# Filler rows in front of the expert lists: eight plain transfers in place of 32 scatters, with a new step order on four engines

### Which function is being tuned?

```
x = x + gat(layernorm(x), adj)          # 4 heads, masked softmax over neighbours
z = layernorm(x)
z = z + causal_attention(rmsnorm(z))    # 4 heads, 2 key/value heads, rope
f = rmsnorm(z)
p = softmax(f @ router.T);  the two best of 8 experts, renormalised -> weights
x = x + z + sum_e weights[:, e] * ((silu(f @ w1[e].T) * (f @ w3[e].T)) @ w2[e].T)
```

### What was edited?

The rows in front are no longer tokens. One tile `padx` (128 rows of zeros) carries the row number 2^20, which is beyond the output's 16384 rows, and SP writes it in front of each of the eight lists by a plain transfer, between the loads of the weights `w1`, `w3` and `w2` at the start. The 32 pads and their five DVE instructions are gone. The scatters of the last two windows (16 of 264) get a bounds check, which skips rows beyond the output. Beside that, the step lists of PE, DVE, ACT and SP are in another order; POOL's list is as before. Other moves that are spoken of below: on PE `T.yT` now stands ahead of `F.t.6`, and `T.f` behind `E.t.1`; on DVE `T.yT` stands ahead of `A.hN`, `E.u.1` ahead of `T.ms` and `E.d.0` ahead of `T.f`; on ACT `A.o2.2` stands ahead of `A.s2.3`; on SP `E.l.6` stands behind the load of the next group and the store of `bs`. Of the tables the diff shows the end of DVE's list and SP's.

```diff
-SKIP = float(2 ** 20)
+SKIP = 2 ** 20
...
-        G.p1.2 E.u.2 A.s2.0 E.g.2 E.d.1 E.x.3 T.lg E.u.3 E.g.3 E.x.4 T.rank A.s2.1 E.u.4 E.d.2 E.g.4 G.p1.3 E.x.5 A.s2.2 E.d.3 N.nx E.u.5
-        T.tab E.x.6 A.s2.3 G.ot E.g.5 E.d.4 A.rb E.u.6 M.na E.g.6 E.d.5""".split(),
...
+        G.p1.2 E.u.2 A.s2.0 E.x.3 E.g.2 E.d.1 T.lg E.u.3 E.d.2 E.g.3 E.x.4 T.rank A.s2.1 E.u.4 E.g.4 G.p1.3 E.x.5 A.s2.2 E.d.3 T.tab N.nx
+        E.u.5 A.s2.3 E.x.6 G.ot E.d.4 E.g.5 A.rb E.u.6 M.na E.g.6 E.d.5""".split(),
...
-        F.l.7 E.l.0 E.l.1 E.l.2 E.l.3 E.l.4 E.l.5 E.l.6 N.nx T.f""".split(),
+        F.l.7 E.l.0 E.l.1 E.l.2 E.l.3 E.l.4 E.l.5 N.nx T.f E.l.6""".split(),
...
                     if isinstance(n, int) and n == 1:
-
+                        sp.wait_ge(S["ready"], 2)
                         sp.dma_start(w1_s[:], w1).then_inc(S["ld_w"], 16)
                         sp.dma_start(w3_s[:], w3).then_inc(S["ld_w"], 16)
+                        for e in range(NE):
+                            sp.dma_start(by_tile[e * REGION], padx[:]).then_inc(S["padsc"], 16)
...
-                        sp.wait_ge(S["padsc"], 16 * NE * GB)
+                        sp.wait_ge(S["padsc"], 16 * NE)
...
-            pool.iota(padx[:, :, C].bitcast(I32), pattern=[[L, GB]], base=0,
-                      channel_multiplier=1).then_inc(S["ready"], 1)
+            pool.iota(padx[:, C:C + 1].bitcast(I32), pattern=[[0, 1]], base=SKIP,
+                      channel_multiplier=0).then_inc(S["ready"], 1)
...
-                    if t < NE // 2:
-                        if i == 0:
-                            pool.wait_ge(S["pad"], 5)
-                        j, e = i % GB, 2 * t + i // GB
-                        pool.indirect_dma_start(routed, bass.IndirectOffsetOnAxis(padi[:, j, e:e + 1], 0), padx[:, j, :], None,
-                                                bounds_check=NE * REGION * L - 1, oob_is_err=False).then_inc(S["padsc"], 16)
...
+                    bound = dict(bounds_check=TOK - 1, oob_is_err=False) if is_last(w) else {}
                     pool.indirect_dma_start(out_rows, bass.IndirectOffsetOnAxis(xt[r][:, C:C + 1].bitcast(I32), 0),
-                                            ys[r][:], None, compute_op=ALU.add).then_inc(S["zs"], 16)
+                                            ys[r][:], None, compute_op=ALU.add, **bound).then_inc(S["zs"], 16)
```

More of the change, by code:

```diff
@@ L56 @@
     "pe": """
[L57 to L59 removed]
+        F.x.7 T.yT F.t.6 G.xn F.u.7 G.h F.d.6 A.hN G.p1.0 A.q E.x.0 F.t.7 T.wo E.u.0 F.d.7 G.o1.0 G.p1.1 E.x.1 A.k E.t.0 E.u.1 G.p1.2 E.x.2
+        E.d.0 G.v1.0 E.u.2 E.t.1 T.f A.s2.0 E.d.1 E.x.3 T.lg G.o1.1 E.t.2 E.u.3 A.s2.1 T.rank E.d.2 G.v1.1 E.x.4 A.o2.0 G.o1.2 E.u.4 G.p1.3
+        G.v1.2 A.v2.0 E.t.3 E.x.5 A.s2.2 E.d.3 A.o2.1 E.u.5 G.o1.3 E.t.4 A.s2.3 G.v1.3 A.v2.1 A.o2.2 E.x.6 G.ot E.d.4 A.v2.2 E.u.6 E.t.5
         A.o2.3 E.d.5 A.v2.3""".split(),
     "dve": """
[L62 to L64 removed]
+        G.xn F.x.7 T.yT A.hN F.d.6 F.u.7 F.g.7 G.p1.0 E.x.0 A.q E.u.0 F.d.7 E.g.0 T.wo E.x.1 G.p1.1 E.u.1 T.ms A.kk E.x.2 E.d.0 E.g.1 T.f
+        G.p1.2 E.u.2 A.s2.0 E.x.3 E.g.2 E.d.1 T.lg E.u.3 E.d.2 E.g.3 E.x.4 T.rank A.s2.1 E.u.4 E.g.4 G.p1.3 E.x.5 A.s2.2 E.d.3 T.tab N.nx
+        E.u.5 A.s2.3 E.x.6 G.ot E.d.4 E.g.5 A.rb E.u.6 M.na E.g.6 E.d.5""".split(),
     "act": """
[L66 to L68 removed]
+        G.xn F.u.7 F.t.6 G.h A.hN F.t.7 G.p1.0 E.u.0 A.v T.wo E.u.1 G.o1.0 E.t.0 G.p1.1 G.v1.0 A.kk E.u.2 E.t.1 T.f A.s2.0 E.t.2 E.u.3 T.lg
+        G.p1.2 G.o1.1 G.v1.1 A.o2.0 T.rank G.o1.2 E.u.4 A.s2.1 E.t.3 G.v1.2 A.v2.0 G.p1.3 A.s2.2 E.u.5 G.o1.3 A.o2.1 E.t.4 G.v1.3 A.v2.1
+        A.o2.2 A.s2.3 E.u.6 A.v2.2 E.t.5 A.o2.3 A.v2.3""".split(),
     "pool": """
@@ L85, in tables @@
     p = np.arange(128, dtype=np.float32)
-    small = np.zeros((128, NSMALL + 2 * GB * NE), np.float32)
+    small = np.zeros((128, NSMALL), np.float32)
     region = np.arange(NE) * REGION * L + L
@@ L92, in tables @@
     small[:, 3 * NE + 1:NSMALL] = np.tile(token - GB * L, (1, 2))
-    small[:, NSMALL:NSMALL + GB * NE] = (token[:, :, None] + region).reshape(128, -1)
-    small[:, NSMALL + GB * NE:] = np.tile(region - L, GB)
     e = np.arange(NE, dtype=np.float32)
@@ L131, in gnn_moe_block @@
         rope = sb("rope", [128, 2, QK])
-        small = sb("small", [128, NSMALL + 2 * GB * NE])
-        tok_reg = small[:, NSMALL:NSMALL + GB * NE].rearrange("p (b e) -> p b e", e=NE)
-        fore = small[:, NSMALL + GB * NE:].rearrange("p (b e) -> p b e", e=NE)
+        small = sb("small", [128, NSMALL])
         expno, region0, partno = small[:, 0:NE], small[:, NE:2 * NE], small[:, 2 * NE:2 * NE + 1]
@@ L192, in gnn_moe_block @@
         slot = two("slot", [L, 2 * GB], I32)
-        padx = sb("padx", [L, GB, ROW])
-        other, far, padi = sb("other", [L, GB, NE]), sb("far", [L, GB, NE]), sb("padi", [L, GB, NE], I32)
+        padx = sb("padx", [L, ROW])
         cnti, fulli = sb("cnti", [128, NE], I32), sb("fulli", [128, NE], I32)
@@ L221, in gnn_moe_block @@
         pT2_ps pT2 pv2 ri2 y yT_ps yT wo_ps x2 sq ve_t r3 fx fx1 fT_ps fT lg_ps route e8 onehot
-        rank_ps base bst0 bst1 sc0 sc1 pad padsc tabw table
+        rank_ps base bst0 bst1 sc0 sc1 padsc tabw table
         last xtr xT h1 h3 htr sg hg hu hsT yp ys
@@ L811, in route2 @@
                     link(dve.tensor_copy(slot[p][:], slotf[:]))
[L812 to L822, removed]
                 def pick(w, n, full, old, experts, tiles):
```

### Where does the old version spend its time?

How to read it: one execution, slowest core, us unless ns; L and a number is a source line. 1 busy time by engine, 2 the same in 40 slices (tenths; PEclk the granted TensorE clock), 3 DMA queues, 4 the chain that set the end, 5 groups by cost and what they waited for, 6 DMA issues and landing times. The chain is left out here.

```text
span 1783.3 us, 40791 instructions
## 1 busy us (share of the span) xinstructions
PE 1533.1 (86%) x10930; PEld 1134.7 (64%) x10930; DVE 1412.0 (79%) x4730; ACT 1059.8 (59%) x4091; POOL 943.3 (53%) x754
## 2 busy tenths in 40 slices
PE   3766887899999999999998999999999999987673
PEld 3444665677776767766676777677666667655452
DVE  3567767888888989988988898998988988865442
ACT  2465545666666666766666666666676666643221
POOL 1134466555556555665555555665555655555433
PEclk9788899999999999999999999999999999999897
DMA  4000121222222222222222222222222222222221
GB/s 129 8 23 28 37 41 31 47 48 47 48 48 50 49 42 41 48 46 45 47 49 48 46 48 49 49 49 43 41 47 44 47 46 49 39 38 45 41 33 18
DMA packets 141849, 79.07 MB, mean 44 GB/s; under 512 B 32984, under 2 KB 137116, under 8 KB 141373
## 3 DMA queue, kind: packets, MB, share of 16 engines
q0 software_dynamic: 47232, 34.92, 14.1%
q1 hardware_dynamic: 94397, 41.54, 9.3%
HBM read 33.13 MB, written 44.86 MB: 44 GB/s over the span
## 5 line engine op out<-in xcount | busy, mean ns | idle before, releaser
L430 POOL DMA_INDIRECT out<-ys,xt x264 | 429.1, 1625 | 506.0 <-DMA out<-ys,xt 288.9
L409 POOL DMA_INDIRECT routed<-fx,slot x256 | 257.0, 1004 | 190.7 <-DVE slot L811 112.4
L1107 PEld LDWEIGHTS bank<-w_s,hsT 128*128 128x128 f32 (+1 forms) x1584 | 205.3, 192 | 102.1 <-issue 93.2
L1107 PE MATMUL bank<-w_s,hsT 128*128 (+1 forms) x1584 | 229.7, 281 | 28.3 <-ACT hsT L571 23.5
L513 ACT ACTIVATE p<-ub,nm 128x128 f32<-128x128 f32 x512 | 198.6, 394 | 22.4 <-DVE nm L733 21.0
L1086 PE MATMUL bank<-w_s,xT 128*128 x528 | 201.4, 463 | 9.9 <-issue 7.0
L570 ACT ACTIVATE hsT<-bank 128x256 f32<-128x256 f32 x264 | 100.9, 382 | 173.5 <-PE bank L1100 156.1
L564 ACT ACTIVATE sg<-bank 128x341 f32<-128x341 f32 x264 | 120.1, 455 | 139.3 <-PE bank L1086 127.4
L890 DVE SCALAR_TENSOR_TENSOR hg<-sg,bank 128x341 f32<-128x341 f32 x264 | 134.0, 508 | 86.2 <-ACT sg L564 73.3
L1090 PE MATMUL bank<-w_s,xT 128*128 x528 | 196.0, 453 | 0.0
L524 ACT ACTIVATE p<-bank,nm 128x128 f32<-128x128 f32 x512 | 181.1, 372 | 8.0 <-DVE nm L739 4.7
(11 more groups left out here) (172 smaller groups left out, 3455.5 us busy)
## 6 DMA issues: line engine op xcount, KB each, us to landing
xt<-routed SPq DMA_DIRECT2D x264, 65.0 KB
xs<-in_x SPq DMA_DIRECT2D x32, 256.0 KB, 3.0
out<-bs SPq DMA_DIRECT2D x32, 256.0 KB
out<-ys,xt POOLq DMA_INDIRECT x264
routed<-fx,slot POOLq DMA_INDIRECT x256
w_s<-in_w SPq DMA_DIRECT2D x2, 1364.0 KB
adj<-in_adj SPq DMA_DIRECT2D x32, 64.0 KB, 2.8
w_s<-in_w SPq DMA_DIRECT2D x2, 512.0 KB
```

What stands on the lines that cost most here:

```text
L409: pool.indirect_dma_start(routed, bass.IndirectOffsetOnAxis(slot[p][:, i:i + 1], 0), fx[i // GB][p][:, i % GB, :], None).then_inc(S[f"sc{p ...
L430: pool.indirect_dma_start(out_rows, bass.IndirectOffsetOnAxis(xt[r][:, C:C + 1].bitcast(I32), 0), ys[r][:], None, compute_op=ALU.add).then ...
L1107: last = pe.matmul(y_p[:, 0:C], hsT[r % 2][0:n, c, :], w2_s[0:n, bass.ds(e, 1), c, :].rearrange("p a c -> p (a c)"), start=c == 0, stop=c ...
```

### How long did it take before?

| what | value |
|---|---|
| time, median of 3 runs (lowest to highest) | 1776.07 us (1769.74 to 1779.81) |
| the profiled execution, its own time | 1785.09 us |
| its span, first to last instruction | 1783.3 us |
| busy share of the span: PE, DVE, ACT, POOL | 86%, 79%, 59%, 53% |
| busiest POOL groups: L430 x264, L409 x256, L415 x32 | 429.1, 257.0, 32.2 us |

### What was predicted before the run?

PE and DVE were taken as nearly full in steady bodies, POOL's serial queue with its pads as setting the pace in bodies 4 to 6. Pads -22 and order +2 gave -20, from 1776.07 to 1756 us, range 1734 to 1777.

### Did it help?

The edit saved 0.66% of the run time.

The changed kernel takes 1762.45 us (median of 6 runs, 1756.24 to 1764.52), the kernel before 1773.24 us on the same chip (6 runs). The ratio is 0.9934 [0.9913, 0.9955]: 0.66% faster, some 11.7 us. The forecast was 1756 us with a range of 1734 to 1777. So the sign and the range held, and the gain is a little over half of the 20 us forecast. The two profiled executions differ by more, 1785.09 to 1764.52 us, because the one of before lies 8 to 13 us above the medians of before in the four comparisons; sizes are therefore taken from ratios of medians, and the traces are used to find places. A ratio is always to the kernel before in the same comparison, on one chip, with its 95% interval behind it. The median of before was 1776.68 us beside e1 to e4, 1771.78 beside e5 to e8 and 1775.10 beside e9 to e11, so times in us from different comparisons can differ by some 5 us for that alone.

The account below looks back on a forecast made before the run.

Parts of the forecast that it names:

- Pads in bodies 4 to 6: POOL's queue in bodies 4 to 6: removing 20 pads of 1.31 us saves 22 us, bounds 10.3 and 31.
- The signs: Changed profile: bodies 4 to 6 about 50 us, first `T.sc` to `rr` 16 to 17, DVE's `rr` waits under 1.
- Pads in bodies 2 and 3: POOL in bodies 2 and 3: removing these pads gains 0, being covered by the `slot` wait; 5.2 us without that cover.
- The eight transfers and the bounds check: SP's queue at the start and last 16 scatters: cost 0; at most 22.7 us for transfers, 4.8 for checks.
- The rule of the Trainium skill on issuing engines: Pads' move to SP: another issuing engine saves only usually small issue time, leaving the time near 1776 us.
- The order: New step lists in the 25 full bodies: sum +1 us, taken as +2, bounds -23 and +24.
- (1): PE's waits ahead of `F.t.6`, 18.4 + 8.4 us: `T.yT` in front only moves the wait behind it, gain 0.
- (2): PE, `T.f` behind `E.t.1`: fills about 0.4 us of each of 13 waits for `fx`, -5 us.
- (3): PE, `E.x.6` moved behind six steps: its waits of 13.1 + 4.8 us can go, -18 us.
- (4): PE, `A.o2.2` directly after `A.v2.1`: PE stands 0.56 us a body for ACT's copy, +14 us.
- (5): ACT, `A.o2.2` before exponentials `A.s2.3`: these, `A.rb` and DVE's end come later, 0.4 us a body, +10 us.
- Slower: Rival, chance 0.11: `hg` of tile 5 behind `T.tab` delays `E.x.6`'s chain up to 2.82 us a body; 1787 us at 1.3.

Follow-up runs that it names:

- e1: The changed kernel with the step order of before (no pads, plain transfers and bounds check kept): 1744.15 us, ratio 0.9825 to the kernel before.
- e4: The changed kernel with `A.o2.2` put back at its old place on PE and ACT: 1761.99 us, ratio 0.9923 to the kernel before.
- e5: The changed kernel with the old step order in bodies 0 to 6 and the new from body 7 on: 1738.59 us, ratio 0.9806 to the kernel before.
- e8: e1 with PE's list alone in the new order, in all bodies: ratio 0.9914 to the kernel before.
- e9: e1 with ACT's list alone in the new order, in bodies 0 to 6 only: ratio 0.9898 to the kernel before.
- e11: e1 with PE's list in the new order in body 1 alone: 1743.83 us, ratio 0.9833 to the kernel before.
- e7: e1 without the eight plain transfers and without the bounds check, rows in front left unwritten: 1737.73 us, ratio 0.981 to the kernel before.
- e10: e1 with DVE's list alone in the new order, in bodies 0 to 6 only: ratio 0.9897 to the kernel before.
- e2: The kernel before, pads and all, with the new step order alone: 1792.98 us, ratio 1.0094 to the kernel before.
- e3: The changed kernel with one PE pair in the old order, `G.p1.1` ahead of `G.o1.0`: 1760.52 us, ratio 0.992 to the kernel before.

### Why the prediction came out, and where its terms were wrong

The time came into the stated range by luck, by two errors of opposite sign: pads forecast at -22 us and measured at -31, order forecast at +2 us and measured at +17.

*Pads in bodies 4 to 6: -22.* Right in mechanism, and nearly in size. From e1's profile the three bodies lose 24.8 us. The first `T.sc` to mask shrinks by 5.1 to 5.2 us in bodies 4 and 5 (four pads), and from there to `rr` by 2.5 to 3.9 us in bodies 4 to 6 (three pads). The signs came as written: 16.3 us from the first `T.sc` to `rr`, DVE's wait for `rr` at 0.26 us, bodies 5 and 6 near 50 us.

*Pads in bodies 2 and 3: "Taken as 0, because POOL reaches their first `T.sc` late and waits for `slot` there".* This step failed. POOL's timeline in body 2 of before:

```profile
118.96 1.20 POOL L409 DMA_INDIRECT routed<-fx,slot  x1 [9.15 <-issue]
120.47 1.29 POOL L415 DMA_INDIRECT routed<-padx,padi  x1 [0.30 <-issue]
...
128.45 0.98 POOL L415 DMA_INDIRECT routed<-padx,padi  x1 [0.30 <-issue]
129.51 0.62 POOL L372 TENSOR_SCALAR mask<-adj 128x512 bf16<-128x512 uint8 x1
```

and of e1:

```profile
117.47 1.21 POOL L406 DMA_INDIRECT routed<-fx,slot  x1 [9.15 <-issue]
...
122.57 0.62 POOL L369 TENSOR_SCALAR mask<-adj 128x512 bf16<-128x512 uint8 x1
```

POOL did stand idle for 9.15 us, but ahead of the first scatter. The pads come behind that wait, and the mask starts behind the last pad with no idle time: 129.51 - 118.96 = 10.55 us against 122.57 - 117.47 = 5.10. The five DVE instructions stood beside this: the first scatter starts 1.02 us behind the end of `slot` with them and without. An idle stretch hides only what can be done in it. The bound of 5.2 us was too low as well, since it counted two pads a body and left out the four in front of the mask; the upper end of 31 us for all pads is what the runs gave.

*The eight transfers and the bounds check: 0.* No run contradicts it (e7). The issue of a plain transfer is 0.81 us (0.58 in e1), inside the bound of 2.8.

*The rule of the Trainium skill on issuing engines* (page "DMA: Bandwidth & Descriptors", section "Issuing engines are not separate DMA queues") gave a time near 1776. Whether the issue was small beside the transfer was not measured, but it counted here: each pad held POOL's own queue for 1.31 us in front of other work, and without the pads e1 is 31 us faster. What issue alone is worth no run shows, since eight transfers stand in place of 32 and five DVE instructions are gone as well.

*The order: "It acts in the 25 full bodies", +2.* This step failed. In the steady bodies the net was right (48.52 to 48.60 us, and e5 equals e1), but the terms behind it were not separate gains and losses. (1) The wait moved in part: 19.8 us stay ahead of `F.t.6` and 9.9 us for `xn` are new, 29.7 us against 26.8 before, so the 0 was about right. (2) The waits for `fx` did not shrink: 10.1 us before, 10.9 now. (3) and (4) both appeared, 13.1 us for `hg` gone to 2.3 and 11.3 us new for `yU`, yet undoing (4) and (5) in e4 gave none of the 24 us back. The rival *Slower* did not come about, because PE now reaches `E.x.6` late enough, as the 2.3 us show; e10 shows it where PE does not. What was left out is the filling: the same lists also order bodies 0 to 6, where many of the steps don't exist yet and nothing stands between the ones that wait for each other. That costs 16 us in the traces, 19 to 23 us of 1776 by the ratios (0.9934 against 0.9825 and 0.9806).

*What stays open.* With the pads in (e2), the traces put only 6.8 us of the order's 16.7 into bodies 0 and 1 and nothing into 2 to 6; 5.5 us lie in the 24 steady bodies, at 0.23 us a body hardly more than two traces of one order differ by, and the rest isn't located; the one profile of before lies above its median, 269.4 us in its end against 260 to 267 in the others. Of the interaction of the lists in bodies 4 to 6 only e10's wait for `hg` is located. Why body 1 is granted a clock between 0.64 (e3) and 0.81 (e8, e11) was not tested.

### What carries over to other kernels?

Before a removed instruction is costed at nothing because its engine was idle, look on which side of the instruction the idle time lies: what stands behind the wait and in front of the next consumer is on the path. An order of steps that is read only in the steady state must be costed in the filling bodies too, where the steps that cover its waits are missing; here a separate list for seven bodies was worth more than anything that the order did in the bodies behind them. Split such a body into PE's busy and idle time before its length is put down to a wait: in e3 and e11 the length followed the clock. And when PE is busy for 45.5 of 48.5 us, small waits at its steps aren't terms of a sum: take one away, and it shows up at the next step.

### What did the runs show of the hardware that was not expected?

Body 2 took 41.87 us in e1 and 43.67 in e7 with the same lists, and the granted clock was the difference that the rows show: 0.99 of the full 2.4 GHz in e1, 0.92 in e7, where a part of the body (91.59 to 97.59 us, at 0.50) ran at 1.2 GHz, and PE was busy for 29.20 and 31.62 us with the same 245 matmuls.

```profile
80.70:122.57 41.87, 29.20 (x245) 19.88 (x235) 33.71 (x112) 30.00 (x111) 10.95 (x10) 0.99 0.07 20
```

```profile
79.59:123.26 43.67, 31.62 (x245) 22.25 (x235) 33.73 (x112) 30.01 (x111) 10.93 (x11) 0.92 0.07 19
```

In the body ahead PE had been busy for 25.85 of 39.42 us in e1 and 24.85 of 38.71 in e7, at a mean clock of 0.68 and 0.70. e5 and e11, with the same lists in body 2, were at 0.92 as well (44.26 and 43.77 us), so e1 is the exception. So in the filling bodies single profiles differ by some 2 us a body, and sums over several bodies are the safer reading.
